# Two transformer layers on one core: another order of work at the start and in the attention steps

**Trace summary.** The page is one execution under the profiler, slowest core; times in us unless marked ns, Lnnn a source line. Parts: engine busy times, 40 slices in busy tenths (PEclk is TensorE's granted clock), DMA queues, the critical chain, the costliest instruction groups (busy, mean ns, idle before and its releaser), DMA issues.

```text
span 473.6 us, 10747 instructions
## 1 busy us (share of the span) xinstructions
PE 419.0 (88%) x4010; PEld 339.6 (72%) x4010; DVE 279.1 (59%) x796; ACT 273.4 (58%) x515; POOL 131.8 (28%) x217
## 2 busy tenths in 40 slices
PE   3775489898889999999998999998899998889997
PEld 1443368677667779878976897798677786768885
DVE  7864467588964326359622763267676566764652
ACT  4433178887586690383067336813678865867562
POOL 3203144253211063036008300714152432121000
PEclk9987589999999999999999999999799998999999
DMA  7944344546544000100000215203336475210112
GB/s 208 213 130 147 103 143 140 152 122 180 159 128 128 21 1 2 26 0 1 0 27 1 51 27 162 88 2 77 120 92 186 142 173 148 72 39 3 51 50 76
DMA packets 51566, 42.51 MB, mean 90 GB/s; under 512 B 33587, under 2 KB 43754, under 8 KB 51510
## 3 DMA queue, kind: packets, MB, share of 16 engines
q1 hardware_dynamic: 51450, 41.80, 31.7%
q0 software_dynamic: 64, 0.02, 0.0%
HBM read 33.20 MB, written 8.29 MB: 88 GB/s over the span
## 4 chain that ended last, share of the span: by engine, by line
PE 54%; DVE 12%; ACT 11%; issue 9%; DMA 6%; SPq 6%; POOL 3%; DVEq 0%; ACTq 0%; POOLq 0%
PE bank L1688 14%; PE bank L1706 4%; PE s_pair L1527 3%; PE bank L1569 2%; PE st_pair L1550 2%; DMA QA<-mT 2%; PE s_pair L1466 2%; PE s_pair L1467 2%; PE s_pair L1473 2%; PE s_pair L1470 2%; PE st_pair L1466 2%; DVE mx L1259 2%; PE st_pair L1467 2%; PE st_pair L1473 2%; PE bank L1579 2%
## 5 line engine op out<-in xcount | busy, mean ns | idle before, releaser
L1259 DVE TENSOR_REDUCE mx<-s_pair 128x8 f32<-128x1024 f32 x62 | 75.7, 1221 | 37.4 <-PE s_pair L1527 36.8
L1688 PE MATMUL bank<-w_sb,hid 128*128 128x144 f32 x640 | 80.5, 286 | 0.9 <-DVE aT L1338 0.9
L1688 PEld LDWEIGHTS bank<-w_sb,hid 128*128 128x128 f32 x640 | 79.6, 190 | 1.8 <-DVE aT L1338 1.2
L965 ACT ACTIVATE pr<-st_pair 128x1024 f32<-128x1024 f32 x64 | 65.9, 1029 | 24.4 <-PE st_pair L1550 24.1
L1014 ACT ACTIVATE hid<-s_pair 128x512 f32<-128x512 f32 x40 | 23.3, 612 | 51.4 <-PE s_pair L1473 51.4
L1527 PE MATMUL s_pair<-KA,QA 81*128 81x128 bf16 x400 | 34.0, 233 | 9.6 <-issue 5.5
L1569 PE MATMUL bank<-pr,V 128*10 128x128 f32 x1024 | 41.1, 280 | 0.0
L1527 PEld LDWEIGHTS s_pair<-KA,QA 81*128 81x128 bf16 x400 | 26.7, 104 | 16.9 <-issue 12.5
L1550 PE MATMUL st_pair<-QA,KA 83*128 83x128 bf16 x416 | 34.0, 228 | 4.1 <-DMA QA<-mT 4.1
L792 POOL TENSOR_TENSOR rstd<-var_eps,minus_half 128x4 f32<-128x4 f32 x16 | 16.3, 1018 | 75.6 <-DVE var_eps L1213 75.5
L836 POOL TENSOR_TENSOR xs<-xs,tmp 128x144 f32<-128x144 f32 x32 | 17.1, 533 | 64.3 <-DVE tmp L1280 38.8
(11 more groups left out here) (279 smaller groups left out, 961.0 us busy)
## 6 DMA issues: line engine op xcount, KB each, us to landing
QA<-qk_scratch SPq DMA_DIRECT2D x25, 324.0 KB
KA<-qk_scratch SPq DMA_DIRECT2D x75, 108.0 KB
qk_scratch<-parts SPq DMA_DIRECT2D x16, 288.0 KB, 3.8
g_att<-gate_scratch SPq DMA_DIRECT2D x16, 144.0 KB, 4.1
g_mlp<-gate_scratch SPq DMA_DIRECT2D x8, 288.0 KB, 4.0
hid<-qk_scratch SPq DMA_DIRECT2D x6, 324.0 KB
hid<-qk_scratch SPq DMA_DIRECT2D x18, 108.0 KB
qk_scratch<-parts SPq DMA_DIRECT2D x16, 96.0 KB, 3.4
```

What stands on the lines that cost most here:

```text
L965: sc.activation(pr[:, Pn % 2, :], st_pair[:, :], ACT.Exp, scale=SCALE).then_inc(s["exp_s"], 1)
L1259: v.tensor_reduce(mx[:, HP * h:HP * (h + 1)], src[:, :].rearrange("p (h k) -> p h k", k=SEQ), AX.X, ALU.max).then_inc(s["max_s"], 1)
L1688: last = te.matmul(dst, hid[:, at:at + SEQ], w2_sb[:, MT1 * e + i, :], start=(i == 0), stop=(i == MT1 - 1))
```

**Timings so far.**

- median of 3 runs: 477.94 us (473.98, 478.56, 477.94)
- the profiled execution, its own time: 475.46 us
- its span, first to last instruction: 473.6 us
- TensorE busy: 419.0 us, 88%
- VectorE, ScalarE, GpSimd busy: 279.1, 273.4, 131.8 us
- mean granted TensorE clock: 0.964

**Task.**

```python
# layer 0
mod = silu(c) @ w_adaln + b_adaln                 # 16 x 864
sh_msa, sc_msa, g_msa, sh_mlp, sc_mlp, g_mlp = split(mod, 6)
h = ln(x) * (1 + sc_msa) + sh_msa
q, k, v = heads(h @ w_qkv + b_qkv)                # 16 heads of 9
o = softmax(q @ k.T * 9 ** -0.5) @ v
x = x + g_msa * (o @ w_proj + b_proj)
xn = ln(x) * (1 + sc_mlp) + sh_mlp
# 4 experts of width 576, the two best of a gate mixed by a softmax
x = x + g_mlp * sum_e(cw_e * (gelu(xn @ w1_e + b1_e) @ w2_e + b2_e))
# layer 1: the same attention with its own weights (ada_w for the modulation, norm weights, wq, wk, wv, wo),
# then one MLP of width 576 with the exact gelu
```

**Change tried.**

- Setup: MOD (0, 1), the second half of layer 0's modulation, is multiplied and copied in the setup, behind the transposes of group 0 on TensorE and behind `rest_round(0)` on ScalarE. GATES 0 moves from behind LOAD_H to in front of group 0's STORE_Rs.
- Banks: the second product of layer 1's modulation goes to bank 7 (SMALL) instead of bank 0, so that the first score product no longer waits for four copies; MOD (1, 0) and MOD (1, 1) move ahead of SPLIT_M 1 and of STATS 2, and MOD (1, 0) no longer stands behind GATES in the list. H_REST 1 stands ahead of SPLIT_M 1.
- Group 0's parts: three QK and PART_R, then the PART_Bs; tile 1's last part is subtracted by VectorE like tile 2's. MOMENTS 1, WEIGHTS_V and APPLY 1 move behind.
- The transfer of a layer's first maxima is issued by ScalarE instead of GpSimd.
- Attention steps: a new list `post` behind PV takes H_REST of groups 2 and 3 of a layer and H_MAIN of the MLP's first group; that group's H_SPLIT comes one step later.

```diff
@@ -67,7 +67,7 @@
 
         HALF = 3 * C
         MOD_BANK = (bank[0][:, 0:P], PREP[:, 0:P])
-        MODT_BANK = ((bank[1], bank[4]), (bank[2], bank[0]))
+        MODT_BANK = ((bank[1], bank[4]), (bank[2], SMALL))
         QK_BANK = ((PREP, bank[1], bank[2]), (PREP, bank[4], bank[5]), (PREP,) * 3, (PREP,) * 3,
                    (PREP, bank[1], bank[2]), (PREP, bank[2], bank[3]), (PREP,) * 3, (PREP,) * 3)
         V_BANK = ((bank[3], SMALL),) + ((PREP, PREP),) * 3 + ((PREP, bank[3]),) + ((PREP, PREP),) * 3
@@ -218,7 +218,7 @@
         def prep_order(L, p):
 
             a0 = NG * L
-            pre, first, mid, late = [], [], [], []
+            pre, first, mid, late, post = [], [], [], [], []
             for i in range(1, G + 2):
                 n, a = place(2 * L + i // NG, i % NG), a0 + i
                 if i < NG:
@@ -262,7 +262,7 @@
                     if r == -15:
                         late.append(("H_MAIN", n))
                     if r == -14:
-                        late.append(("H_REST", n))
+                        post.append(("H_REST", n))
                     if r == -13:
                         late.append(("H_SPLIT", n))
                     if -12 <= q <= -10:
@@ -283,8 +283,10 @@
                         first.append(("MOMENTS", n))
                     if r in (2, 3):
                         first.append(("APPLY", (n, (0, 1) if r == 2 else (2, 3))))
-                    if i == NG and r in (4, 5, 6):
-                        late.append((("H_MAIN", "H_REST", "H_SPLIT")[r - 4], n))
+                    if i == NG and r == 4:
+                        post.append(("H_MAIN", n))
+                    if i == NG and r in (5, 7):
+                        late.append(("H_REST" if r == 5 else "H_SPLIT", n))
             if p == 0:
                 late += [("G_ATT", (a0, 0)), ("G_ATT", (a0, 1))]
             if L == 0:
@@ -300,13 +302,13 @@
                 late.append(("G_MLP", NG * L))
             if p in (NP - 3, NP - 1):
                 late.append(("UP_PE", (L, 0, (p - NP + 3) // 2)))
-            return pre, first, mid, late
+            return pre, first, mid, late, post
 
         def attention_step(L, p):
 
             B0, P0 = BATCH * L, NP * L
             b, h = p // PAIRS, p % PAIRS
-            pre, first, mid, late = prep_order(L, p)
+            pre, first, mid, late, post = prep_order(L, p)
             yield from pre
             if p == 0:
                 yield "SCORE", P0
@@ -327,6 +329,7 @@
             yield from late
             if 0 <= p - 1:
                 yield "PV", P0 + p - 1
+            yield from post
             if h == 1 and 0 <= b - 1:
                 yield "ATT_T", B0 + b - 1
 
@@ -353,41 +356,39 @@
 
             if L == 1:
                 return
-            yield "QK", (0, 0)
             yield "STATS", 1
-            yield "PART_R", (0, 0)
+            for t in range(PARTS):
+                yield "QK", (0, t)
+                yield "PART_R", (0, t)
             yield "PART_B", (0, 0)
             yield "STORE", (0, 0)
             yield "MOMENTS", 1
-            yield "QK", (0, 1)
-            yield "PART_R", (0, 1)
             yield "PART_B", (0, 1)
+            yield "PART_C", (0, 1)
             yield "STORE", (0, 1)
-            yield "WEIGHTS_V", 0
-            yield "QK", (0, 2)
-            yield "PART_R", (0, 2)
             yield "PART_B", (0, 2)
-            yield "APPLY", (1, (0, 1))
             yield "PART_C", (0, 2)
             yield "STORE", (0, 2)
+            yield "GATES", 0
             yield "STORE_R", (0, 1)
             yield "STORE_R", (0, 2)
+            yield "WEIGHTS_V", 0
+            yield "APPLY", (1, (0, 1))
             yield "APPLY", (1, (2, 3))
-            yield "MOD", (0, 1)
+            yield "MODT", (0, 1)
             yield "V", (0, 0)
             yield "V", (0, 1)
-            yield "MODT", (0, 1)
             yield "H_MAIN", 1
+            yield "H_REST", 1
+            yield "MOD", (1, 0)
             yield "SPLIT_M", 1
-            yield "H_REST", 1
             yield "SPLIT_R", 1
+            yield "MOD", (1, 1)
             yield "STATS", 2
             yield "MOMENTS", 2
             yield "APPLY", (2, (0, 1))
             yield "LOAD_H", 0
             yield "LOAD_H", 1
-            yield "GATES", 0
-            yield "MOD", (1, 0)
             yield "QK", (1, 0)
             yield "PART_R", (1, 0)
             yield "PART_B", (1, 0)
@@ -401,7 +402,6 @@
             yield "PART_B", (1, 2)
             yield "STORE", (1, 1)
             yield "STORE_R", (1, 1)
-            yield "MOD", (1, 1)
             yield "LOAD", 2
 
         def mlp_order(L, g):
@@ -823,11 +823,6 @@
                 gp.tensor_tensor(mp[:, 1, :], mx[:, :], mp[:, 0, :], ALU.subtract).then_inc(s["msplit"], 1)
                 pool.wait_ge(s["msplit"], 2 * B + 2)
 
-            def store_max(B):
-
-                pool.wait_ge(s["mt_c"], B + 1)
-                gp.dma_start(QAs[slot_of(B)][SROWS:MROWS, :, :], mT[:, :]).then_inc(s["m_first"], 16)
-
             def residual_sum(B):
 
                 t = B % BATCH
@@ -872,12 +867,10 @@
             for what, i in program():
                 if what == "MOMENTS":
                     inverse_deviation(i)
-                if what == "PART_B" and i != (0, 2):
+                if what == "PART_B" and i not in ((0, 1), (0, 2)):
                     part_c(*i)
                 if what == "MAX" and i % PAIRS == PAIRS - 1:
                     max_split(i // PAIRS)
-                if what == "MAX_T" and i % BATCH == 0:
-                    store_max(i)
                 if what == "PROJ":
                     residual_sum(i)
                 if what == "H_SPLIT" and split_by_pool(i):
@@ -954,6 +947,11 @@
                 act.wait_ge(s["mt_mm"], B + 1)
                 need(act, *max_landed(B - 1))
                 sc.copy(mT[:, :], SMALL[0:2 * HEADS, 0:SEQ // 2].bitcast(BF16)).then_inc(s["mt_c"], 1)
+
+            def store_first_max(B):
+
+                act.wait_ge(s["mt_c"], B + 1)
+                sc.dma_start(QAs[slot_of(B)][SROWS:MROWS, :, :], mT[:, :]).then_inc(s["m_first"], 16)
 
             def exp_pair(Pn):
                 act.wait_ge(s["st_mm"], Pn + 1)
@@ -1042,6 +1040,7 @@
             h_main(0)
             h_round(0)
             rest_round(0)
+            mod_out(0, 1)
 
             for what, i in program():
                 if what == "QK":
@@ -1060,6 +1059,8 @@
                     rest_round(i)
                 if what == "MAX_T":
                     m_out(i)
+                    if i % BATCH == 0:
+                        store_first_max(i)
                 if what == "SCORE":
                     exp_pair(i)
                 if what == "PV" and i % PAIRS == PAIRS - 1:
@@ -1513,7 +1514,6 @@
                     pe.wait_ge(s["part_r"], 3 * a + 3)
                     need(pe, "gelu", MT0 * NG * (a // NG))
                 if Pn == 0:
-                    pe.wait_ge(s["gate_c"], 4)
                     pe.wait_ge(s["h_rest"], 2)
                 if B == 0:
                     pe.wait_ge(half_ld[h], QK_LOADS)
@@ -1584,7 +1584,7 @@
                 pe.wait_ge(s["msplit"], 2 * B + 2)
                 need(pe, "mt_c", B)
                 if B % BATCH == 0:
-                    need(pe, *(("v_ready", 2) if B == 0 else ("gate_s", 4 * NG)))
+                    need(pe, *(("gate_c", 4) if B == 0 else ("gate_s", 4 * NG)))
                 te.transpose(SMALL[:, 0:SEQ // 2].bitcast(BF16), mp_pad[:, :],
                              identb[:, :]).then_inc(s["mt_mm"], 1)
 
@@ -1608,7 +1608,7 @@
                 if half == 0:
                     pe.wait_ge(s[f"ld_ada{L}"], NADA)
                 if L == 1:
-                    need(pe, *(("part_r", 3) if half == 0 else ("mod_read", 2)))
+                    need(pe, *(("part_r", 3) if half == 0 else ("v_ready", 2)))
                 dst, cols = MODT_BANK[L][half][0:BATCH, 0:HALF], slice(half * HALF, (half + 1) * HALF)
                 te.matmul(dst, cT[:, :], ada_m[L][:, cols], start=True, stop=False)
                 te.matmul(dst, cTr[:, :], ada_r[L][:, cols], start=False, stop=True).then_inc(s["mod_mm"], 1)
@@ -1639,6 +1639,7 @@
                 modulation_T(0, 0)
                 transposes(0, False)
                 transposes(0, True)
+                modulation(0, 1)
 
             def up(L, g, m):
```

**Predicted.** A chain of waits at the start was taken as the bound, TensorE's work afterwards. Front -3.1, attention +0.3 - 1.2 gave -4.0 from 475.46: 471.5, plus 0.5 for the runs' median: 472.0 us, range 466.5 to 476.

**After the run.** The edit saved 0.77% of the run time.

The changed kernel takes 473.44 us (median of 20 runs, 467.94 to 478.27), the kernel before beside it 476.84 (20 runs). The ratio is 0.9923, 95% interval [0.9895, 0.9952]: 3.7 us faster, between 2.3 and 5.0. All ratios leave out slow executions, those over 1.5% above the fastest of their kernel. The forecast was 472.0, 0.85% down, with 0.60 on a change too small to be told from none. The profiled execution took 473.70 (span 471.9), only 1.8 less than the 475.46 of before.

What follows compares the result with a forecast made beforehand.

Steps and rivals of the forecast that it cites:

- The front sum: Start of the kernel: -1.4 us at the first row maxima and -1.7 from the first maxima's transfer, together -3.1.
- Group 1, the new bound: Start, group 1: VectorE's 4.17 us of group 2's work keeps part_r (1, 0) until 38.5; first row maxima gain 1.4.
- the lower level: Setup and group 0: the lower of two TensorE clock levels, 0.50 granted; a MOD pair costs 1.62 us there, 0.90 at the higher.
- The first maxima: Transfer before the first transposed product: issued by ScalarE, it lands before the fourth row maximum ends; 1.7 us gained.
- I take 1.7: the row nearest is SP's: First maxima's transfer: landing priced nearer SP's 3.06 us than GpSimd's 4.98, gaining 1.7 instead of 0.8.
- The attention steps: H_REST behind PV costs +0.1 us four times, taken as 0.3; H_SPLIT one step later gives -0.6 twice, -1.2.
- a sign of being wrong: Attention steps: an exponential 1 us later after its predecessor at H_REST would show the forecast wrong.
- the same instructions: Attention steps: argument against a late exponential, that ScalarE's old order had the same instructions ahead of it.
- VectorE's detour does not bind: Rival, 20%: at the start part_r (1, 0) follows part_a directly; -6.9 us in all, 469.
- The clock stays low through MOD (1, 0): Rival, 10%: TensorE stays at the low clock in group 1's modulation; 1.4 us less gain, 473.4.
- The exponential is late: Rival, 5%: moved evictions delay the next step's exponential by 1.50 us in all six places, +9.0; 481.
- The transfer lands as before: Rival, 15%: the first maxima's transfer lands no quicker from ScalarE; 0.9 us less gain, 473.

Runs made afterwards that it cites:

- the kernel with the modulation last: Kernel with statistics between group 1's part_r and H_REST put back, plus both halves of layer 1's modulation behind the first score product: 468.87 us, ratio 0.9858.
- its neighbour: Changed kernel with group 2's statistics between group 1's part_r, APPLY behind the first row maxima, H_REST ahead of PV again: 469.80 us, ratio 0.9870.

**Why the prediction was right, point by point.**

**The front sum, -3.1: -2.99 in the trace.** Its mechanism holds. MOD (0, 1) took 1.62 a pair, from 13.44 to 16.61 (forecast 13.5 to 16.8); GpSimd's subtraction is at 22.11 (21.7); the split of the rest ends at 34.57 (34.3), part_r (1, 0) starts at 38.60 (38.5), the first row maxima at 42.90 (42.9). In between, the sum left out a step: MOMENTS 1 stands on VectorE ahead of the added subtraction, so the value weights are ready at 25.95 (24.85), the evictions start at 30.08 (29.1) and LOAD_H at 27.92 (27.3). The transposes of group 1 (1.5 instead of 1.9) and smaller differences behind them gave that back. "Group 1, the new bound" is shown twice: with the longest wait removed alone, part_r (1, 0) stands right behind APPLY and the time gains nothing, and with VectorE's detour taken away the first row maxima come 2.84 sooner behind part_a.

That the trace meets -3.1 to 0.1 is luck all the same. Two other kernels have the same front, and their first exponentials are at -4.11 (old steps) and -2.17 (H_REST put back). Most of that lies in QK of group 0, whose passes change from 0.63 to 0.40 at different times: here between 19.11 and 19.80, with the old steps before the first of them, with H_REST put back between 20.12 and 20.85. One pass of each kernel, in this order:

```profile
19.11 0.63 PE L1471 MATMUL s_pair<-hlo,wqk_hi 128*128 128x512 f32 x1
```

```profile
19.08 0.39 PE L1466 MATMUL st_pair<-hhi,wqk_hi 128*128 128x512 f32 x1
```

```profile
20.12 0.63 PE L1467 MATMUL st_pair<-hhi,wqk_lo 128*128 128x512 f32 x1
```

The three average -3.1. The granted clock reads 1.00 from 16.5 to 19.5 in all three, and 1.00 where MOD (0, 1) took 1.62. So for these early stretches "the lower level" of the prediction rests on durations alone: a pass of 0.63 is what the kernel with the modulation last shows at a granted clock of 0.52, one of 0.40 what its neighbour shows at 1.00.

**The first maxima, -1.7: right in this trace, not borne out by the time.** The product is released by the fourth row maximum, as forecast. But GpSimd in its place costs nothing measurable, and ScalarE alone gains nothing. From issue to the product's start GpSimd's four transfers, all waited for, took 5.11 before (49.88 and 54.99), 4.89 with the gates alone, 4.74 with the steps alone, and 4.21 in the changed kernel. Of ScalarE's nine, two were waited for, 4.91 and 4.52; the other seven landed in at most 4.25, one of them in at most 3.46. So the traces lean to a quicker landing from ScalarE, but one issuer's spread is as wide as the distance between the two, and traffic differs. What ScalarE saves each time is the start of the issue, 0.03 after the copy instead of 0.77; the issue holds its queue for 1.24, not "up to 0.77", with nothing waiting behind it but the first exponential. So the term that was mis-sized, as far as the time shows it, is "I take 1.7: the row nearest is SP's": alone it gave at most 0.9. The rule of the Trainium skill ("DMA: Bandwidth & Descriptors", section "Issuing engines are not separate DMA queues"), that issuing from several engines saves the sequencer's time only, makes 0.8 of it, which the time allows. The traces agree with it in two places and not in a third. With GpSimd in the changed kernel the product comes 0.70 later, where the fourth row maximum and not the transfer ends ScalarE's wait; with the gates moved, ScalarE brings the product 0.79 nearer to the first row maxima; in the kernel before it is 1.60 nearer.

**The attention steps, +0.3 - 1.2: sign right, size too small.** H_REST: around group 2's H_REST TensorE's waits go from 0.99 + 0.23 to 0.38 + 0.50 + 0.47, +0.1 as forecast, and putting it back changes nothing in the time. But layer 1 shows what I named as a sign of being wrong: from exponential 34 to 35 the changed kernel and the one with GpSimd's transfer take 3.73 and 3.72, at a granted clock of 0.50. The other two kernels with H_REST behind PV take 2.77 and 2.78, at 0.95 and 1.00, and all with it ahead 2.75 to 2.77, at 0.82 and more. So at the lower level the moved evictions can cost 0.97 at one of the four places; whether the old order would cost as much at that level, no run shows. H_SPLIT: the 0.99 of the earlier trace rows is 0.38 now (the line at 142.24), the forecast's -0.6; but the copy-out a step earlier stood behind the same roundings, and TensorE's 0.33 for it is gone too: -0.94, and exponential 28 gains 0.97 on 27. H_MAIN behind PV, "the same instructions" in my rivals and without a term in the sum, gives another 0.2: exponential 25 comes 0.23 later, behind the moved evictions, and 26 makes up 0.44. Before, TensorE idled 0.60 for a copy-out behind the evictions; what is left is the 0.34 at 135.97. The two lines of before:

```profile
134.15 0.66 PE L1579 MATMUL bank<-ident,osb 128*128 128x128 f32 x4 [0.60 <-ACT osb L972]
...
139.74 0.66 PE L1579 MATMUL bank<-ident,osb 128*128 128x128 f32 x4 [0.33 <-ACT osb L972]
```

Together 1.2 a layer, not 0.6. In the time the steps alone gave 2.1, between 0.8 and 3.4, so the forecast's 0.9 is at the edge of what they allow.

**What I did not price** are the transfers that TensorE waits for around exponential 10. They moved the profiled execution by 3.2, which is more than what its 1.8 lacks of the 3.7 of the runs. Why the loads take 5.00 after the last issue here and 3.20 in the kernel with GpSimd's transfer, where the stretch 90 to 95 us moved 174 GB/s against 166, stays open.

**The rivals.** "VectorE's detour does not bind" is refuted by the gates alone. "The clock stays low through MOD (1, 0)" did not come: its passes took 0.90. "The exponential is late" came in part: 0.23 at each H_MAIN, and 0.97 at one H_REST in two kernels of four, far from 1.50 in all six places. "The transfer lands as before" is the one that the experiments leave half open. The forecast's 472.0 is 1.4 below the median; its -4.0 on one profiled execution is within the interval of 2.3 to 5.0. That the total fits is in part luck: the transfer's 1.7 is not borne out by the time, and the attention steps gave more than their 0.9.

**What stays open:** how much of the 2.8 us of the start (ratio 0.9941 without the steps) belongs to the transfer, and how much to gates, banks and order together; the gates alone and the transfer alone are each below what these runs resolve, and banks and order were not tried alone.

**What to carry to other kernels.**

Before a long wait is removed, look at every engine that meets the waiting one at the next hand-over: here ScalarE's 4.71 was worth under 1 us, because VectorE had only 0.84 of slack ahead of the same hand-over. Work that nobody is waiting for yet (statistics of a later group) goes behind the hand-over on such an in-order engine: that was worth 2.84 at the first row maxima, 2.1 at the transposed product and some 2.5 in the time, about as much as the change gained at the start. A difference of under 1 us between two single traces is no proof: the same front differed by 1.9 between three of them. And matrix passes that run beside other work are priced by what the chain waits for them (0.86), not by their length (1.8 a pair).

**What the runs showed of the hardware.**

From 95 to 100 us of the changed kernel TensorE was busy throughout and still had a granted clock of 0.69, after a wait of 2.63; a load that made TensorE wait 2.35 longer was followed by a loss of 3.2 in this execution. With the same instructions ahead of them, the passes of QK of group 0 took 0.39 to 0.42 from the first on in one execution and 0.63 until 20.12 in another, while the granted clock read 1.00 in both; the first row maxima were 1.95 apart. ScalarE's queue is held 1.24 us by the issue of the small transfer, GpSimd's 0.77. From issue to the product that reads it, the same transfer took 4.21 to 5.11 with GpSimd as issuer; with ScalarE it took 4.52 and 4.91 in two traces and at most 4.25 in seven.
